# Scores of the second phase: one plain fp32 product per head pair on 64 rows of the array, in place of three products of split halves on all 128 rows

### What is the reference?

```python
# x: (8, 2048, 512) fp32; 16 heads of 32; 64 landmarks (means over 32 tokens)
qkv = x @ Wqkv + bqkv                                  # 512 -> 1536
q_l, k_l = landmark means of q * scale and of k
attn1 = softmax(q   @ k_l^T)      # 2048 x 64 per head: "SI" of phase 2
attn2 = softmax(q_l @ k_l^T)      #   64 x 64 per head: "SIM"
attn3 = softmax(q_l @ k^T)        #   64 x 2048 per head: "S" of phase 1
out = attn1 @ (pinv(attn2, 6 iterations) @ (attn3 @ v)) @ Wout + bout
x = layernorm(x + out)
x = layernorm(x + int8_quantized(x) @ int8_quantized(rhs))
```

### Which lines change?

In phase 2 the queries are kept as one plain fp32 tile `Q` (two groups of heads written by ACT, two by DVE, in parallel) instead of a rounded high part `QH` by ACT and then a low part `QL` by DVE. The landmark keys are one fp32 tile `KL` instead of `KLH` and `KLL`. SI multiplies a head pair (64 rows) per matmul, 128 tokens wide out and 128 columns of keys in; the two halves of the array's rows write to two different PSUM banks. So 12 fp32r matmuls of 256 columns per SI become 8 plain fp32 matmuls of 128 columns on 64 rows. The head pairs stand in another order in the scores (`q*G+g`), which AT follows. SIM takes the landmarks straight from `LMS`, on 32 rows each: 16 plain fp32 matmuls of 64 columns instead of 24 fp32r matmuls of 128 columns, and no longer waits for the high and low parts of the landmarks. The four step tables hold the same kinds of steps in another order (and one new ACT step, KL).

```diff
                     elif kind == "SIM":
-                        pe.wait_ge(lm_lo, b * 8 + 8)
-                        pe.wait_ge(lm_hi, b * 12 + 12)
-                        for p in range(PAIRS):
-                            cols = slice((p % 2) * P, (p % 2) * P + P)
-                            mm = mm3(EB[p // 4][:, (p % 4) * P:(p % 4 + 1) * P], QLH[:, p // 2, cols], QLL[:, p // 2, cols],
-                                     KLH[:, p // 2, cols], KLL[:, p // 2, cols], True, True)
+                        pe.wait_ge(lm_sum, b + 1)
+                        for g in range(G):
+                            for i in range(4):
+                                r, at = slice(32 * i, 32 * i + 32), 64 * (i % 2)
+                                mm = nc.tensor.matmul(EB[i // 2][at:at + 64, g * LM:(g + 1) * LM], LMS[r, g, :],
+                                                      LMS[r, G + g, :], start=True, stop=True)
...
                     elif kind == "SI":
                         _, d, s = st
                         if s == 0:
-                            pe.wait_ge(q_lo, (b * DUOS + d) * 4 + 4)
+                            pe.wait_ge(q_act, b * DUOS + d + 1)
+                            pe.wait_ge(q_dve, b * DUOS + d + 1)
+                            if d == 0:
+                                pe.wait_ge(kl_done, b * 4 + 4)
...
                         for g in range(G):
-                            q = (g, slice(s * P, (s + 1) * P))
-                            mm = mm3(SBANK[:, s * 1024 + g * 256:s * 1024 + (g + 1) * 256], QH[:, q[0], q[1]],
-                                     QL[:, q[0], q[1]], KLH[:, g, :], KLL[:, g, :], True, True)
+                            for q in range(2):
+                                r, at = slice(64 * q, 64 * q + 64), s * 1024 + (q * G + g) * P
+                                mm = nc.tensor.matmul(SBANK[:, at:at + P], Q[r, g, s * P:(s + 1) * P],
+                                                      KL[r, g, q * P:(q + 1) * P], start=True, stop=True)
...
                     elif kind == "Q":      # ScalarE
...
-                        for k in range(2):
-                            g = 2 * half + k
-                            nc.scalar.activation(QH[:, g, :], SBANK[:, half * 512 + k * 256:half * 512 + (k + 1) * 256],
-                                                 ACT.Identity, bias=BIAS[:, g:g + 1]).then_inc(q_hi, 1)
+                        for g in range(2):
+                            ins = nc.scalar.activation(Q[:, g, :], SBANK[:, g * 256:(g + 1) * 256], ACT.Identity,
+                                                       bias=BIAS[:, g:g + 1])
+                        ins.then_inc(q_act, 1)
...
                     elif kind == "Q":      # VectorE
...
-                        for k in range(2):
-                            g = 2 * half + k
-                            nc.vector.scalar_tensor_tensor(
-                                QL[:, g, :], SBANK[:, half * 512 + k * 256:half * 512 + (k + 1) * 256], BIAS[:, g:g + 1],
-                                QH[:, g, :].bitcast(F32), ALU.add, sub).then_inc(q_lo, 1)
+                        for g in range(2, 4):
+                            ins = nc.vector.tensor_scalar(Q[:, g, :], SBANK[:, g * 256:(g + 1) * 256], BIAS[:, g:g + 1],
+                                                          None, ALU.add)
+                        ins.then_inc(q_dve, 1)
```

The low part of the landmark keys (four DVE subtractions per batch) is gone, and the tables begin, for example, their second phase on PE so:

```diff
-ET6.3 PINV20 YT5 AV6.2 AV6.3 ET7.0 Q0.0 AV7.0 ET7.1 ET7.2 Q0.1 YT6 AV7.1 PINV21 ET7.3 SI0.0 AV7.2 SI0.1 AV7.3
+ET7.0 Q0.0 ET7.1 Q0.1 AV7.0 YT6 ET7.2 AV7.1 SI0.0 PINV21 ET7.3 SI0.1 AV7.2 PINV22 AV7.3 Q1.0 PINV23 YT7 Q1.1 PINV24
```

More of the change, by code:

```diff
@@ L64 @@
 PE_STEPS = steps("""
[L65 to L69, removed]
@@ L70 @@
-K3.1 AV4.1 V1.5 V1.6 V1.7 ET4.3 S6.0 PINV14 AV4.2 S6.1 YT3 ET5.0 PINV15 AV4.3 ET5.1 K3.2 K3.3 AV5.0 AV5.1 ET5.2
-PINV16 S6.2 S6.3 ET5.3 PINV17 YT4 AV5.2 AV5.3 S7.0 S7.1 S7.2 PINV18 ET6.0 ET6.1 S7.3 PINV19 ET6.2 AV6.0 AV6.1
-ET6.3 PINV20 YT5 AV6.2 AV6.3 ET7.0 Q0.0 AV7.0 ET7.1 ET7.2 Q0.1 YT6 AV7.1 PINV21 ET7.3 SI0.0 AV7.2 SI0.1 AV7.3
-PINV22 Q1.0 PINV23 YT7 Q1.1 PINV24 TR0.0.0 TR0.0.1 TR0.1.0 TR0.1.1 MFIN SI1.0 SI1.1 AT0.0 AT0.1 Q2.0 Q2.1 PJ0.0
-PJ0.1 TR1.0.0 TR1.0.1 TR1.1.0 TR1.1.1 SI2.0 TU0.0 SI2.1 FF0.0 TU0.1 AT1.0 AT1.1 FF0.1 Q3.0 PJ1.0 PJ1.1 TR2.0.0
@@ L75 @@
[L75 to L79, removed]
@@ L80 @@
-FF6.0 FF6.1 PJ7.0 PJ7.1 K0.0 K0.1 TU7.0 TU7.1 FF7.0 FF7.1 K0.2 K0.3
+V0.0 V0.1 LM V0.2 LMT V0.3 V0.4 SIM S0.0 V0.5 V0.6 PINV0 S0.1 S0.2 S0.3 PINV1 V0.7 S1.0 ET0.0 PINV2 ET0.1 S1.1 K1.0
+S1.2 S1.3 ET0.2 AV0.0 AV0.1 PINV3 ET0.3 K1.1 K1.2 K1.3 S2.0 AV0.2 AV0.3 ET1.0 PINV4 ET1.1 S2.1 S2.2 S2.3 AV1.0 ET1.2
+PINV5 AV1.1 ET1.3 AV1.2 PINV6 YT0 AV1.3 ET2.0 S3.0 ET2.1 PINV7 AV2.0 YT1 S3.1 S3.2 ET2.2 S3.3 K2.0 K2.1 AV2.1 K2.2
+K2.3 S4.0 S4.1 S4.2 ET2.3 PINV8 ET3.0 AV2.2 AV2.3 PINV9 ET3.1 S4.3 AV3.0 ET3.2 PINV10 V1.0 YT2 PINV11 AV3.1 AV3.2
@@ new lines @@
+ET3.3 S5.0 V1.1 V1.2 V1.3 S5.1 PINV12 ET4.0 K3.0 K3.1 AV3.3 V1.4 V1.5 V1.6 PINV13 S5.2 S5.3 ET4.1 V1.7 YT3 PINV14
+AV4.0 AV4.1 ET4.2 ET4.3 PINV15 S6.0 ET5.0 AV4.2 K3.2 K3.3 AV4.3 ET5.1 PINV16 S6.1 S6.2 ET5.2 S6.3 AV5.0 PINV17 AV5.1
+ET5.3 AV5.2 YT4 PINV18 S7.0 S7.1 AV5.3 S7.2 ET6.0 ET6.1 PINV19 S7.3 ET6.2 AV6.0 ET6.3 AV6.1 PINV20 YT5 AV6.2 AV6.3
+ET7.0 Q0.0 ET7.1 Q0.1 AV7.0 YT6 ET7.2 AV7.1 SI0.0 PINV21 ET7.3 SI0.1 AV7.2 PINV22 AV7.3 Q1.0 PINV23 YT7 Q1.1 PINV24
+TR0.0.0 TR0.0.1 TR0.1.0 TR0.1.1 MFIN SI1.0 SI1.1 AT0.0 AT0.1 Q2.0 Q2.1 PJ0.0 PJ0.1 TR1.0.0 TR1.0.1 TR1.1.0 TR1.1.1
@@ new lines @@
+SI2.0 TU0.0 TU0.1 SI2.1 FF0.0 AT1.0 AT1.1 FF0.1 Q3.0 PJ1.0 PJ1.1 TR2.0.0 TR2.0.1 TR2.1.0 TR2.1.1 Q3.1 TU1.0 SI3.0
+SI3.1 TU1.1 AT2.0 AT2.1 FF1.0 FF1.1 PJ2.0 PJ2.1 TR3.0.0 TR3.0.1 Q4.0 TR3.1.0 TR3.1.1 Q4.1 TU2.0 AT3.0 AT3.1 SI4.0
+FF2.0 TU2.1 SI4.1 FF2.1 PJ3.0 PJ3.1 Q5.0 Q5.1 TU3.0 TR4.0.0 TR4.0.1 TR4.1.0 TR4.1.1 FF3.0 TU3.1 SI5.0 FF3.1 SI5.1
+AT4.0 AT4.1 Q6.0 PJ4.0 PJ4.1 TR5.0.0 TR5.0.1 Q6.1 TR5.1.0 TR5.1.1 SI6.0 TU4.0 SI6.1 FF4.0 TU4.1 AT5.0 AT5.1 FF4.1
+Q7.0 PJ5.0 PJ5.1 TR6.0.0 TR6.0.1 TR6.1.0 TR6.1.1 Q7.1 TU5.0 SI7.0 SI7.1 FF5.0 TU5.1 AT6.0 AT6.1 FF5.1 PJ6.0 PJ6.1
@@ L81 @@
+TR7.0.0 TR7.0.1 TR7.1.0 TR7.1.1 TU6.0 FF6.0 TU6.1 AT7.0 AT7.1 FF6.1 PJ7.0 PJ7.1 K0.0 K0.1 TU7.0 TU7.1 FF7.0 FF7.1
+K0.2 K0.3
 """)
 ACT_STEPS = steps("""
[L83 to L96, removed]
@@ L97 @@
-TD7.0.0 TD7.0.1 TD7.1.0 XN6.0 XN6.1 TD7.1.1 RO6.0 RO6.1 QZ6.0 ON5.0 QZ6.1 AD7.0 ON5.1 AD7.1 SC6.0 SC6.1 XT5 XT6
-XT7 ON6.0 XN7.0 K0.0 XN7.1 RO7.0 K0.1 ON6.1 RO7.1 QZ7.0 QZ7.1 SC7.0 SC7.1 K0.2 K0.3 ON7.0 ON7.1
+XSB V0.0 V0.1 LM V0.2 LMT V0.3 V0.4 SIM KL V0.5 V0.6 PINV0 EXP0.0 PINV1 EXP0.1 V0.7 ET0.0 EXP0.2 EXP0.3 ET0.1 K1.0
+ET0.2 ET0.3 K1.1 EXP1.0 EXP1.1 K1.2 EXP1.2 K1.3 EXP1.3 YC0 ET1.0 ET1.1 PINV4 ET1.2 PINV5 ET1.3 EXP2.0 EXP2.1 YC1
+ET2.0 EXP2.2 ET2.1 EXP2.3 ET2.2 K2.0 K2.1 EXP3.0 EXP3.1 K2.2 EXP3.2 K2.3 ET2.3 PINV8 ET3.0 YC2 EXP3.3 PINV9 ET3.1
@@ new lines @@
+ET3.2 V1.0 EXP4.0 EXP4.1 ET3.3 V1.1 V1.2 EXP4.2 V1.3 ET4.0 K3.0 PINV12 K3.1 V1.4 YC3 V1.5 V1.6 EXP4.3 PINV13 ET4.1
+EXP5.0 V1.7 ET4.2 ET4.3 EXP5.1 ET5.0 EXP5.2 K3.2 K3.3 ET5.1 YC4 EXP5.3 PINV16 ET5.2 EXP6.0 PINV17 ET5.3 EXP6.1 EXP6.2
+EXP6.3 YC5 ET6.0 ET6.1 ET6.2 ET6.3 EXP7.0 PINV20 EXP7.1 ET7.0 YC6 EXP7.2 EXP7.3 ET7.1 Q0.0 ET7.2 PINV21 ET7.3 YC7
+EX0.0 XT0 EX0.1 Q1.0 PINV24 TD0.0.0 TD0.0.1 TD0.1.0 TD0.1.1 MFIN AD0.0 EX1.0 AD0.1 Q2.0 EX1.1 XT1 TD1.0.0 TD1.0.1
+TD1.1.0 XN0.0 XN0.1 TD1.1.1 RO0.0 RO0.1 QZ0.0 QZ0.1 SC0.0 AD1.0 AD1.1 EX2.0 SC0.1 EX2.1 Q3.0 TD2.0.0 TD2.0.1 TD2.1.0
@@ new lines @@
+XN1.0 XN1.1 TD2.1.1 RO1.0 ON0.0 ON0.1 QZ1.0 RO1.1 QZ1.1 AD2.0 AD2.1 SC1.0 EX3.0 EX3.1 SC1.1 TD3.0.0 XN2.0 TD3.0.1
+Q4.0 TD3.1.0 TD3.1.1 RO2.0 XN2.1 QZ2.0 ON1.0 AD3.0 AD3.1 RO2.1 ON1.1 QZ2.1 SC2.0 EX4.0 SC2.1 EX4.1 XN3.0 Q5.0 XN3.1
+RO3.0 QZ3.0 RO3.1 TD4.0.0 TD4.0.1 TD4.1.0 TD4.1.1 QZ3.1 ON2.0 ON2.1 EX5.0 AD4.0 SC3.0 AD4.1 EX5.1 SC3.1 Q6.0 XT2 XT3
+XT4 XT5 TD5.0.0 TD5.0.1 XN4.0 XN4.1 TD5.1.0 TD5.1.1 RO4.0 QZ4.0 RO4.1 ON3.0 QZ4.1 ON3.1 AD5.0 SC4.0 AD5.1 EX6.0 SC4.1
+EX6.1 Q7.0 TD6.0.0 TD6.0.1 TD6.1.0 XN5.0 TD6.1.1 XN5.1 RO5.0 ON4.0 ON4.1 QZ5.0 RO5.1 QZ5.1 SC5.0 AD6.0 EX7.0 AD6.1
@@ L99 @@
+SC5.1 EX7.1 XT6 XT7 TD7.0.0 TD7.0.1 XN6.0 TD7.1.0 TD7.1.1 XN6.1 RO6.0 ON5.0 QZ6.0 RO6.1 ON5.1 QZ6.1 SC6.0 AD7.0 AD7.1
+SC6.1 ON6.0 ON6.1 XN7.0 K0.0 XN7.1 RO7.0 K0.1 RO7.1 QZ7.0 QZ7.1 SC7.0 SC7.1 K0.2 K0.3 ON7.0 ON7.1
 """)
 DVE_STEPS = steps("""
-XSB V0.0 V0.1 V0.2 LMT V0.3 V0.4 SIM M0.0 V0.5 M0.1 M0.2 M0.3 MAX0 V0.6 V0.7 PINV1 M1.0 M1.1 ET0.0 ET0.1 PINV2
-ET0.2 ET0.3 PINV3 K1.0 M1.2 M1.3 MAX1 K1.1 K1.2 M2.0 M2.1 K1.3 ET1.0 M2.2 M2.3 MAX2 YC0 ET1.1 PINV5 ET1.2 ET1.3
-YT0 ET2.0 PINV6 M3.0 M3.1 ET2.1 YC1 M3.2 K2.0 K2.1 M3.3 MAX3 ET2.2 K2.2 PINV7 K2.3 ET2.3 YT1 ET3.0 YC2 PINV9
@@ L104 @@
[L104 to L113, removed]
@@ L114 @@
-AM5.0 ZS4.0 ZS4.1 TD6.0.0 TD6.0.1 Q7.0 Q7.1 TD6.1.0 TD6.1.1 AM5.1 SH7.0 SH7.1 AD6.0 AD6.1 ZS5.0 SU7.0 SU7.1
-YA6.0 YA6.1 TD7.0.0 TD7.0.1 AM6.0 AM6.1 TD7.1.0 TD7.1.1 ZS5.1 XT5 XT6 AD7.0 AD7.1 XT7 ZS6.0 YA7.0 YA7.1 ZS6.1
```

(82 more changed lines are left out.)

17 lines of the change are left out of this document (9 added, 8 removed).

### What did one profiled run look like?

The page is one execution under the profiler, slowest core; times in us unless marked ns, Lnnn a source line. Parts: engine busy times, 40 slices in busy tenths (PEclk is TensorE's granted clock), DMA queues, the critical chain, the costliest instruction groups (busy, mean ns, idle before and its releaser), DMA issues.

```text
span 3049.8 us, 68652 instructions
## 1 busy us (share of the span) xinstructions
PE 2888.1 (95%) x25737; PEld 2571.9 (84%) x25808; DVE 2224.5 (73%) x4201; ACT 1654.8 (54%) x2957; POOL 1179.1 (39%) x1650
## 2 busy tenths in 40 slices
...
DMA packets 84404, 155.74 MB, mean 51 GB/s; under 512 B 8256, under 2 KB 41024, under 8 KB 79680
## 3 DMA queue, kind: packets, MB, share of 16 engines
...
## 4 chain that ended last, share of the span: by engine, by line
issue 56%; POOL 23%; PE 18%; DVE 1%; ACT 1%; POOLq 1%; DMA 0%; ACTq 0%; DVEq 0%
POOL PR L491 4%; POOL ZB L499 4%; POOL XR L487 4%; POOL RSTD L467 3%; POOL ZB L500 3%; PE WORK L524 2%; PE WORK L525 2%; PE WORK L526 2%; PE SBANK L524 2%; PE SBANK L526 2%; PE SBANK L525 2%; PE EB L756 1%; POOL XL L457 1%; POOL NMR L468 1%; POOL RSTD L465 1%
## 5 line engine op out<-in xcount | busy, mean ns | idle before, releaser
L491 POOL TENSOR_TENSOR PR<-PR,SM 128x1024 f32<-128x1024 f32 x128 | 242.8, 1908 | 1546.4 <-DVE SM L1124 1546.4
L524 PE MATMUL WORK<-WSH,XH 128*128 128x256 f32 x1024 | 295.0, 288 | 3.5 <-issue 3.5
L524 PE MATMUL SBANK<-XH,WQH 128*128 128x256 f32 x1024 | 298.3, 291 | 0.0
L525 PE MATMUL WORK<-WSL,XH 128*128 128x256 f32 x1024 | 290.6, 284 | 0.0
L526 PE MATMUL WORK<-WSH,XL 128*128 128x256 f32 x1024 | 290.5, 284 | 0.0
L526 PE MATMUL SBANK<-XH,WQL 128*128 128x256 f32 x1024 | 289.3, 282 | 0.0
L525 PE MATMUL SBANK<-XL,WQH 128*128 128x256 f32 x1024 | 289.2, 282 | 0.0
L874 ACT CAST ETB<-WORK 128x512 fp32r<-128x512 f32 x256 | 147.7, 587 | 236.2 <-PE WORK L634 207.1
L994 DVE SCALAR_TENSOR_TENSOR KT<-WORK,BIAS,KT 64x512 fp32r<-64x512 f32 x256 | 192.0, 750 | 107.5 <-ACT KT L798 104.0
L798 ACT ACTIVATE KT<-WORK,BIAS 64x512 fp32r<-64x512 f32 x256 | 175.0, 683 | 175.9 <-PE WORK L526 172.5
L1083 DVE TENSOR_TENSOR ETB<-WORK,ETB 128x512 fp32r<-128x512 f32 x256 | 174.2, 688 | 124.0 <-ACT ETB L874 122.1
...
## 6 DMA issues: line engine op xcount, KB each, us to landing
...
XR<-_attn_hidden_states_dram SPq DMA_DIRECT2D x128, 256.0 KB, 2.7
out_dram<-ZB SPq DMA_DIRECT2D x128, 256.0 KB, 2.1
...
```

What stands on the lines that cost most here:

```text
L491: nc.gpsimd.tensor_tensor(pr, pr, SM[:, s, :].rearrange("p (h a) -> p h a", a=1).to_broadcast([P, HEADS, LM]), ALU.mult).then_inc(b_norm, 1)
L524: nc.tensor.matmul(out_ap, lh, rh, start=start, stop=False)
L525: nc.tensor.matmul(out_ap, lh, rl, start=False, stop=False)
```

### What were the times without the change?

| what | value |
| --- | --- |
| median of 3 runs | 3055.35 us (3053.57 to 3058.96) |
| the profiled execution | 3051.62 us, span 3049.8 us |
| mean granted TensorE clock | 0.981 |
| PE busy | 2888.1 us (95%), 25737 instructions |
| DVE busy | 2224.5 us (73%) |
| ACT busy | 1654.8 us (54%) |
| POOL busy | 1179.1 us (39%) |

### What was predicted before the run?

The prediction took PE, busy 95% of the span, to bound the kernel. Its terms summed to about 85 - 15 = 70 us less: 2985 us, with 2950 to 3035 us holding it 8 times in 10.

### What happened to the run time?

New time over old: 0.9778, so faster.

| | before | after |
| --- | --- | --- |
| median | 3054.46 us (3053.27 to 3058.96, 4 runs) | 2986.88 us (2985.09 to 2991.20, 4 runs) |
| span of the profiled execution | 3049.8 us | 2985.2 us |
| mean granted TensorE clock | 0.981 | 0.981 |

The ratio is 0.9778, 95% interval 0.9761 to 0.9795: 67.6 us less.

A forecast was written before the change was run, and what follows sets the result against it.

The forecast's parts named there:

- two row halves overlap: At SI in phase 2, products on the two row halves, a bank each, overlap: 0.88 us, up to 1.1 us, per SI.
- The term for the small landmark product (SIM): SIM loses some 1 us per batch and most of its 8.7 us landmark waits, SI its 5.8 us: 15 to 20 us.
- the term for SI: In phase 2, each SI gets 0.35 to 0.55 us shorter on PE: 45 to 70 us in all.
- The rival of the forecast: Row halves with the same output columns do not overlap: SI 1.76 us, kernel about 3080 us; chance of slower 0.11.
- Given back: the waits for YB grow by 10 to 20 us: TU's waits for YB, 67.5 us, hang on an unshortened DVE, POOL and ACT chain and grow 10 to 20 us.
- The new tables win or lose a few microseconds: The new step tables may change the kernel's time by a few microseconds either way.

### Why the time fell by as much as predicted

The forecast was 2985 us, and the kernel took 2986.9. The mechanism was right: PE sets the end, and two row halves overlap. That the total came within 2 us is luck in good part. The term for the small landmark product (SIM) was too small by half, the term for SI, the scores of phase 2, counted for more than it brought at the end, and these offset each other. The forecast's own sum also took 85 us of gains, where the middles of its two ranges (45 to 70 and 15 to 20 us) add up to 75.

**The main cause** is PE time at two places of about equal weight. PE is busy 95% of the span before and after, and plain fp32 products on parts of the array's rows take less of it than three split products on all rows, as long as neighbouring products use different rows. With SIM changed alone in the old kernel it took 3023.3 us instead of 3057.4: 34 us. With the new SI and its queries as well, under the old step tables, it took 2993.5 us: another 30 us. With the new tables it took 2986.9 us, a difference inside what the runs scatter. At SI the gain hangs on the alternation of rows: with only the order of its eight products changed, so that four on one row half come before four on the other, the kernel took 3026.2 us, 39 us more.

**"The two row halves overlap", right.** The forecast took this over from the pseudo-inverse, whose blocks use different rows and different columns, and priced an SI at 0.88 to 1.1 us; one SI takes 1.09 us and two in a row 2.06 us. In the trace its instructions start in pairs, 7 ns within a pair and 105 ns from pair to pair. In the kernel with the halves one after the other most start 105 to 112 ns apart singly, and the same 16 take 1.64 us. The rival of the forecast, 1.76 us for SI and 3080 us for the kernel, had the cost of an SI without overlap nearly right; the alternation of halves is what avoids it. Its kernel time was too high: at 3026.2 us even that kernel was faster than before, since the landmark product's gain stayed and SI (201 us in all against 191) was only 10 us dearer than the three split products. The Trainium skill (TensorE: Matmul & The Clock Gate, Part 3: Packing small matmuls, and Why this matters for your kernels) states that products in different row groups run at the same time and that a product of few rows costs alone what one of 128 rows does; the trace agrees, with 1.09 us for the 16 instructions in turn and 1.64 us, 0.10 us each, for the same one half after the other, against 0.11 us for a plain fp32 instruction of the same width on all rows.

The two halves of an SI write to different PSUM banks, and no run here had them in one bank. The Trainium skill (TensorEngine Tiling (Array Packing), Gotcha 1) states that different row tiles cannot access the same bank at the same time. The trace goes against that as a general rule: the two blocks of the pseudo-inverse, 64 rows each, write to one bank, to different output rows, and still their instructions start in pairs 7 ns apart, 32 of them in 1.08 us. What one bank would cost the halves of an SI, which write to the same output rows, was not tried.

**"The gain at SI is 45 to 70 us", right on PE, at its lower edge, and about two thirds of it at the end.** On PE the SI went from 191 to 146 us. The forecast had priced the old SI at 1.44 us from the distance of its products; it took 1.49 us in the mean. Between two kernels with the same tables and the same landmark product, old SI and new SI, SI's time fell by 45 us and the kernel's by only 30 us (27 us of span). PE's waits did not change in sum; its steps outside SI took 18 us more.

**"Given back: the waits for YB grow by 10 to 20 us", near in size and wrong in kind.** Some 12 us were given back, but the waits in front of the step that reads YB (the transposes ahead of the quantized product) were 79.8 us after and 79.5 before, and in the pair of kernels with equal tables they even fell, from 80.4 to 75.5 us. Part of what this pair gave back is TensorE's clock. Busy time in stretches of 5 us in the first duos of the second batch (stretch: its length, then busy time and number of instructions of PE, PEld, DVE, ACT, POOL, then the granted clock, the DMA share and GB/s), the changed kernel first, then the old kernel with the new landmark product alone:

```profile
611.00:616.00 5.00, 4.22 (x38) 3.54 (x37) 3.76 (x11) 2.82 (x5) 2.71 (x9) 1.00 0.48 119
616.00:621.00 5.00, 3.19 (x25) 2.56 (x26) 4.83 (x10) 3.57 (x6) 1.87 (x2) 0.67 0.31 94
```

```profile
621.00:626.00 5.00, 4.11 (x33) 3.67 (x31) 3.88 (x10) 3.58 (x7) 3.12 (x9) 1.00 0.61 152
626.00:631.00 5.00, 4.11 (x34) 3.62 (x36) 4.90 (x8) 3.25 (x5) 1.43 (x2) 1.00 0.18 62
```

And what PE did there in the changed kernel:

```profile
614.06 1.16 PE L706 MATMUL SBANK<-KL,Q 64*128 64x128 f32 x16
617.60 0.56 PE L757 MATMUL WORK<-IDENT,YB 128*128 128x128 bf16 x4 [2.38 <-ACT YB L936]
618.37 0.59 PE L757 MATMUL WORK<-IDENT,YB 128*128 128x128 bf16 x4 [0.21 <-ACT YB L936]
618.88 2.08 PE L706 MATMUL SBANK<-KL,Q 64*128 64x128 f32 x16
```

This first wait of phase 2 in front of the step that reads YB is the same in every batch of a kernel: 1.72 us before and with the new landmark product alone, 2.04 us with the new SI and the old tables, 2.38 us in the changed kernel, where a second wait of 0.2 to 0.4 us follows. Behind the wait shown the granted clock was 0.67 over 5 us, so part of that stretch ran at the lower of the two levels, 1.2 GHz instead of 2.4, and the next SI took 2.0 us instead of 1.09. Such a stretch stands at this place in seven of the eight batches of the changed kernel and in all eight of its version with old tables; before it stands in two, and with the new landmark product alone in one. The length of the wait does not decide it alone. In the old kernel with only the landmark products changed and their waits kept, the wait is 1.72 us in every batch too, and the stretch stands in four of the eight. Here are its second and its fifth batch, first the step behind the wait, then the 5 us around it:

```profile
630.69 0.38 PE L752 MATMUL WORK<-IDENT,YB 128*128 128x128 bf16 x4 [1.72 <-ACT YB L929]
...
1745.37 0.38 PE L752 MATMUL WORK<-IDENT,YB 128*128 128x128 bf16 x4 [1.72 <-ACT YB L929]
```

```profile
630.00:635.00 5.00, 4.24 (x35) 3.76 (x37) 4.90 (x8) 3.26 (x5) 1.30 (x2) 1.00 0.24 81
1745.00:1750.00 5.00, 4.39 (x24) 3.61 (x26) 4.90 (x8) 1.73 (x3) 0.99 (x1) 0.66 0.10 34
```

What else decides was not tried. Added up over all stretches of 10 us (1 minus the granted clock, times 10 us, where it is under 0.99), 54 us were lost in the kernel with the old SI and 67 us in the one with the new SI and the same tables. Not all of this costs time: PE is idle in part of it, and SI's share is already in its 45 us. PE's steps outside SI that began at the lower clock took 84 us in the one and 97 us in the other; with half of that counted as the price of the clock, an estimate, it made some 7 of the 18 us. The other 11 us are spread over several steps, and their cause stays open. Of the 68 us between the kernel before and the changed one the clock explains none: the same sum is 57 and 58 us, and both have a mean granted clock of 0.981. Within one kernel the time goes with it: of the four runs of the changed kernel with old tables one had a mean granted clock of 0.984 and took 2984.3 us, and the others, at 0.978 to 0.979, took 2992.7 to 2995.5 us.

**"SIM loses 1 us per batch, with its waits and SI's 15 to 20 us", the term that missed.** It was 34 us (29 by the spans). Two things were not priced. The 24 split products of SIM are 128 columns wide, and they start 0.11 us apart, as against 0.12 us for those 256 wide; so SIM took 2.73 us in a usual batch and up to 5.17 us in the three where PE was below its full clock, 26.5 us in all; the new products take 5 us. And the waits that the forecast counted as most of the gain are the smaller part: with the waits left in and only the products and their readers on VectorE changed the kernel took 3025.1 against 3055.8 us, 31 of the 34 us. SI's own wait, which was to go, stayed (5.8 and 5.5 us).

**"The new tables win or lose a few microseconds", nothing against it.** With the tables of the kernel before, the changed kernel took 2993.5 us, at the same ratio of 0.978 to the kernel before; a difference clear of the noise does not show.
